# An attention and feed-forward layer: another order of projections, query transpositions, weight sums and GpSimd's rotations

**Profiler page.** The page is one execution under the profiler, slowest core; times in us unless marked ns, Lnnn a source line. Parts: engine busy times, 40 slices in busy tenths (PEclk is TensorE's granted clock), DMA queues, the critical chain, the costliest instruction groups (busy, mean ns, idle before and its releaser), DMA issues.

```text
span 109.7 us, 2116 instructions
## 1 busy us (share of the span) xinstructions
PE 98.8 (90%) x681; PEld 80.3 (73%) x681; DVE 77.8 (71%) x195; ACT 66.8 (61%) x143; POOL 60.9 (56%) x99
## 2 busy tenths in 40 slices
PE   5979999839999999996999979999999999999910
PEld 2327867527989988885797969788878787899900
DVE  1089878998979799878397954384635774578882
ACT  5017465357795493839668794925567536786770
POOL 1000009681662696998989932507786444599830
PEclk9999999999999999999999999999999999999997
DMA  2899967400000000000000000000000000000334
GB/s 63 259 405 357 422 245 224 164 0 3 0 0 6 0 0 3 3 6 0 0 0 0 0 6 0 0 0 0 0 6 0 3 0 0 0 9 0 107 132 143
DMA packets 3644, 7.04 MB, mean 64 GB/s; under 512 B 1329, under 2 KB 2609, under 8 KB 3377
## 3 DMA queue, kind: packets, MB, share of 16 engines
q1 hardware_dynamic: 3488, 6.76, 17.4%
q10 hardware_dynamic: 144, 0.14, 0.5%
HBM read 5.85 MB, written 1.05 MB: 63 GB/s over the span
## 4 chain that ended last, share of the span: by engine, by line
PE 63%; POOL 12%; DVE 10%; DMA 5%; issue 4%; ACT 4%; POOLq 0%; DVEq 0%; ACTq 0%
PE bank L994 7%; DMA early<-early_dram 5%; PE middle L1035 5%; PE front L1035 5%; PE bank L1046 5%; PE middle L1046 5%; PE front L1046 5%; PE bank L906 4%; PE front L967 4%; PE bank L1035 4%; PE middle L978 4%; PE bank L916 4%; PE bank L1015 3%; POOL gu_lo L378 3%; PE bank L938 2%
## 5 line engine op out<-in xcount | busy, mean ns | idle before, releaser
L353 POOL TENSOR_TENSOR wqkv<-qraw,table 128x256 f32<-128x256 f32 x8 | 5.7, 716 | 23.6 <-DVE xT_lo L703 15.5
L994 PEld LDWEIGHTS bank<-vblk,prT 128*128 128x128 f32 x128 | 15.5, 191 | 2.2 <-issue 1.7
L994 PE MATMUL bank<-vblk,prT 128*128 128x34 f32 x128 | 16.4, 273 | 0.0
L388 POOL TENSOR_TENSOR hid_lo<-sh,hid_hi 128x512 fp32r<-128x512 f32 x7 | 9.0, 1291 | 6.7 <-ACT hid_hi L480 6.7
L732 DVE TENSOR_REDUCE nmax<-front 128x16 f32<-128x1024 f32 x8 | 9.8, 1222 | 2.7 <-PE front L967 2.7
L739 DVE TENSOR_TENSOR sh<-front,nmax 128x512 f32<-128x512 f32 x16 | 10.3, 686 | 0.3
L540 ACT ACTIVATE prT<-middle 128x512 f32<-128x512 f32 x16 | 9.5, 595 | 1.5 <-PE middle L978 1.3
L554 ACT ACTIVATE pr<-sh 128x512 f32<-128x512 f32 x16 | 10.1, 629 | 0.5 <-DVE sh L739 0.5
L978 PE MATMUL middle<-const,pr 128*128 128x128 f32 x64 | 9.7, 273 | 0.0
L1015 PE MATMUL bank<-wo,oT 128*128 128x256 f32 x32 | 8.8, 397 | 0.0
L967 PE MATMUL front<-kblk,qT 64*128 64x256 f32 x64 | 8.3, 379 | 0.5 <-ACT qT L459 0.5
(11 more groups left out here) (143 smaller groups left out, 266.5 us busy)
## 6 DMA issues: line engine op xcount, KB each, us to landing
ffn_mem<-gu_dram SPq DMA_DIRECT2D x1, 1408.0 KB, 8.7
xT_mem<-xT_dram SPq DMA_DIRECT2D x2, 512.0 KB, 6.4
xT_mem<-x_dram SPq DMA_DIRECT2D x1, 1024.0 KB, 4.9
out_dram<-ffn_mem SPq DMA_DIRECT2D x8, 128.0 KB, 1.7
ffn_mem<-dw_dram SPq DMA_DIRECT2D x1, 768.0 KB, 9.8
const<-const_dram SPq DMA_DIRECT2D x1, 451.5 KB, 6.6
wqkv<-wqkv_dram SPq DMA_DIRECT2D x1, 384.0 KB, 5.9
wo<-wo_dram SPq DMA_DIRECT2D x1, 256.0 KB, 7.7
```

Source lines behind the costliest of these rows:

```text
L994: last = mm(pv_bank[:, at:at + 2 * (HD + 1)], prT[:, k % 3, j, :], vblk[:, g // NT, kv, :, :], start=True, stop=True)
```

**Starting point.**

- median of three runs: 112.84 us (111.67 to 113.12)
- profiled execution: 111.46 us, span 109.7 us
- TensorE busy: 98.8 us, 90% of the span
- VectorE busy: 77.8 us, 71%
- ScalarE busy: 66.8 us, 61%
- GpSimd busy: 60.9 us, 56%
- TensorE busy from 15 to 25 us: 7.69 of 10 us
- TensorE busy from 25 to 37 us: 12.00 of 12 us
- TensorE busy from 37 to 52 us: 14.26 of 15 us

**Task.**

```python
imp = (gelu(x @ W1 + b1) @ W2 + b2)[..., 0]           # x: 2 x 512 x 256
idx = sort(top_k(imp, 64))                              # 64 keys of each sequence
k, v = split(take(x, idx) @ Wkv, 2)                     # 4 kv heads of 16
k, q = rope(k, idx), rope(x @ Wq, arange(L))            # 16 heads of 16
scores = q @ k.T * 0.25; scores[idx > position] = -1e9
attn = softmax(scores) * sigmoid(imp[idx])
x = layernorm(x + (attn @ v) @ Wo)
g, u = (x @ gate_w.T) * gate_s, (x @ up_w.T) * up_s     # 704 wide
x = layernorm(x + (silu(g) * u) @ down_w.T * down_s)
```

**Change tried.** TensorE transposes query tile 0 ahead of the last part of projection 4. Projections 5 and 6 come at step 0 and 7 at step 1, ahead of the transposition of tile 1; tile 2 is transposed at step 2 and later ones a step later than before. At step 3 the first weighing goes ahead of the scores of tile 2. ScalarE follows that order, copies out the selected values in VectorE's place, and starts splitting the feed-forward weights at step 2 (step 0 before). VectorE does three compare groups of the second sequence ahead of step 0 (two before). GpSimd's rotation 2 waits for no compare group; rotation 3 now waits for the selection matrices. GpSimd mixes normalisations and low pieces in another order. The weight sums are taken two at a time at steps 11, 13 and 15, and their flag has another bank and a later step.

```diff
-        QT_AT, NORM_LAG, OT_LAG, WO_LAG, LN_LAG, X1T_LAG = -3, 4, 5, 6, 6, 8
+        QT_AT, NORM_LAG, OT_LAG, WO_LAG, LN_LAG, X1T_LAG = -2, 4, 5, 6, 6, 8
...
-        SUMS_AT, FLAG_AT = 9, 15
+        SUMS_IN = {11: (0, 1), 13: (2, 3), 15: (4, 5)}
+        HIGHS_AT, FLAG_AT = 2, 16
...
-            for g in range(2):
-                rope(g)
-            pool.wait_ge(s_ahead, aheads(1, NT // 2 - 1))
+            rope(0)
+            rope(1)
             rope(2)
-            pool.wait_ge(s_ahead, aheads(1, NT - 1))
+            pool.wait_ge(s_S2, NT * NB)
             rope(3)
-            pool.wait_ge(s_S2, NT * NB)
             rope(4)
...
-            for piece in range(2):
-                gu_low(piece)
+            gu_low(0)
             norm1(1)
-            for piece in range(2, GU_PIECES):
-                gu_low(piece)
-            for g in range(2, G):
+            gu_low(1)
+            gu_low(2)
+            norm1(2)
+            gu_low(3)
+            dw_low(0)
+            norm1(3)
+            dw_low(1)
+            for g in range(4, G):
...
+            def take_values(b):
+
+                act.wait_ge(s_kc, b + 1)
+                act.wait_ge(s_ks1, b + 1)
+                act.wait_ge(s_ks2, b + 1)
+                act.activation(sel[:, b, V_AT:V_AT + KVW], sel_bank[:, V_AT:V_AT + KVW], ACT.Copy).then_inc(s_selv, 1)
...
             take_imp(1)
+            take_values(0)
+            take_qT(0)
             take_qkv(NT)
             gate_exp(0)
-            take_qT(0)
             for step in range(STEPS):
+                if step == 0:
+                    take_qkv(NT + 1)
+                    take_qkv(NT + 2)
+                elif step == 1:
+                    take_qkv(NT + 3)
+                    take_qT(1)
...
+                if step == 2:
+                    take_qT(2)
+                for j in SUMS_IN.get(step, ()):
+                    low_sum(j)
...
-                v.tensor_copy(sel[:, b, V_AT:V_AT + KVW], sel_bank[:, V_AT:V_AT + KVW]).then_inc(s_sel, 1)
...
             topk_own(1)
-            for c in range(NT // 2):
+            for c in range(NT - 1):
                 topk_ahead(1, c)
...
-                    for c in range(NT // 2, NT):
-                        topk_ahead(1, c)
+                    topk_ahead(1, NT - 1)
...
-                if 2 * g + X1T_LAG > FLAG_AT:
-                    pe.wait_ge(s_flag, 1)
...
+            qT_mm(0)
             qkv_mm(NT, (1,))
-            qT_mm(0)
...
                 if step == 0:
                     scores(0)
-                if NT + 1 + step < G:
-                    qkv_mm(NT + 1 + step)
-                if step == 0:
+                    qkv_mm(NT + 1)
+                    qkv_mm(NT + 2)
+                elif step == 1:
+                    qkv_mm(NT + 3)
                     qT_mm(1)
-                k = step - PT_LAG
-                if 0 <= k < NHT:
-                    probs_T(k)
-                if step == COUNTS_AT:
+                    probs_T(0)
+                    scores(1)
+                elif step == 2:
                     for c in range(NT):
                         count_mm(1, c)
-                g = tile_at(step, SCORES_AT)
-                if g is not None and g > 0:
-                    scores(g)
+                    qT_mm(2)
+                elif step == 3:
+                    probs_T(1)
+                    weigh(0)
+                    scores(2)
+                    select(1)
+                else:
...
                     pe.wait_ge(s_lo_sum, SUMS)
-                    pe.wait_ge(s_x1lo, SUMS_AFTER)
-                    mm(sel_bank[0:1, 0:SUMS], ones, lo_sums[:, :], start=True, stop=True).then_inc(s_flagp, 1)
+                    pe.wait_ge(s_sh, NHT)
+                    mm(flag_bank[0:1, 0:SUMS], ones, lo_sums[:, :], start=True, stop=True).then_inc(s_flagp, 1)
```

More of the change, by code:

```diff
@@ L193, in layer_kernel @@
         names = """warm xhi xlo xhi1 xlo1 wqkv_hi wqkv_lo gu_hi gu_lo dw_hi dw_lo lo_sum flagp flag identb ones eps half h hT impb imp ownp impc ahead counts rank S2 eg eg1 gate
-            qkv qraw qc qs qr qTp qT selp sel kc ks1 ks2 krep kT kblk gatem vblk maskT
+            qkv qraw qc qs qr qTp qT selp sel selv kc ks1 ks2 krep kT kblk gatem vblk maskT
             scores nmax sh pr prTp prT pv rden o oTp oT wo y1 st1 mv1 ve1 rs1 nm1 x1 x1Tp x1T x1lo
@@ L198, in layer_kernel @@
         (s_warm, s_xhi, s_xlo, s_xhi1, s_xlo1, s_wqkv_hi, s_wqkv_lo, s_gu_hi, s_gu_lo, s_dw_hi, s_dw_lo, s_lo_sum, s_flagp, s_flag, s_identb, s_ones, s_eps, s_half, s_h, s_hT, s_impb, s_imp, s_ownp, s_impc, s_ahead, s_counts, s_rank, s_S2, s_eg, s_eg1,
-         s_gate, s_qkv, s_qraw, s_qc, s_qs, s_qr, s_qTp, s_qT, s_selp, s_sel, s_kc, s_ks1, s_ks2, s_krep, s_kT,
+         s_gate, s_qkv, s_qraw, s_qc, s_qs, s_qr, s_qTp, s_qT, s_selp, s_sel, s_selv, s_kc, s_ks1, s_ks2, s_krep, s_kT,
          s_kblk, s_gatem, s_vblk, s_maskT, s_scores, s_nmax, s_sh, s_pr, s_prTp, s_prT, s_pv, s_rden, s_o,
@@ L224, in layer_kernel @@
         pv_bank, oT_bank, wo_bank, sel_bank = bank[4], bank[5], bank[6], bank[7]
+        flag_bank = bank[1]
         def tok(g):
@@ L234, in layer_kernel @@
         SCORES_AT = -1
-        QT_AT, NORM_LAG, OT_LAG, WO_LAG, LN_LAG, X1T_LAG = -3, 4, 5, 6, 6, 8
+        QT_AT, NORM_LAG, OT_LAG, WO_LAG, LN_LAG, X1T_LAG = -2, 4, 5, 6, 6, 8
         GU_AT = NHT + 1
-        COUNTS_AT, PICK_AT, SELECT_AT, KEYS_AT, MASK_AT = 2, 2, 3, 4, 5
+        PICK_AT, KEYS_AT, MASK_AT = 2, 4, 5
         STEPS = 2 * (G - 1) + X1T_LAG + 1
         SUMS = GU_PIECES + DW_PIECES
-        SUMS_AT, FLAG_AT = 9, 15
+        SUMS_IN = {11: (0, 1), 13: (2, 3), 15: (4, 5)}
+        HIGHS_AT, FLAG_AT = 2, 16
         def tile_at(step, lag):
@@ L303, in values @@
             engine.wait_ge(s_gatem, b + 1)
+            engine.wait_ge(s_selv, b + 1)
             v4 = sel[:, b, V_AT:V_AT + KVW].rearrange("p (h d) -> p h d", d=HD)
@@ L416, in gu_low, with dw_low @@
                 low(gu_lo, gu, gu_hi, piece, GU_PIECES, s_gu_hi, s_gu_lo)
-            for piece in range(2):
-                gu_low(piece)
+            def dw_low(piece):
+                low(dw_lo, dw, dw_hi, piece, DW_PIECES, s_dw_hi, s_dw_lo)
+            gu_low(0)
             norm1(1)
-            for piece in range(2, GU_PIECES):
-                gu_low(piece)
-            for g in range(2, G):
+            gu_low(1)
[6 more added lines that the diff above has]
+            for g in range(4, G):
                 if g == G - 1:
@@ L427, in _ @@
                 norm1(g)
-                if g < 2 + DW_PIECES:
-                    low(dw_lo, dw, dw_hi, g - 2, DW_PIECES, s_dw_hi, s_dw_lo)
             for n in range(LOWS_BEFORE, NB * NI):
@@ L459, in take_qT @@
                 act.activation(qT[:, :, tok(g)], oT_bank[:, 0:D].rearrange("p (c t) -> p c t", c=DC), ACT.Copy).then_inc(s_qT, 1)
+            def take_values(b):
[3 more added lines that the diff above has]
+                act.activation(sel[:, b, V_AT:V_AT + KVW], sel_bank[:, V_AT:V_AT + KVW], ACT.Copy).then_inc(s_selv, 1)
             def gate_exp(b):
-                act.wait_ge(s_sel, 2 * b + 1)
+                act.wait_ge(s_sel, b + 1)
                 act.activation(eg[:, b:b + 1], sel[:, b, IMP_AT:IMP_AT + 1], ACT.Exp, scale=-1.0).then_inc(s_eg, 1)
@@ L523, in _ @@
             take_imp(1)
+            take_values(0)
+            take_qT(0)
             take_qkv(NT)
             gate_exp(0)
-            take_qT(0)
             for step in range(STEPS):
+                if step == 0:
[4 more added lines that the diff above has]
+                    take_qT(1)
                 g = tile_at(step, QT_AT)
-                if g is not None and g > 1:
+                if g is not None and g > 2:
                     take_qT(g)
-                if NT + 1 + step < G:
-                    take_qkv(NT + 1 + step)
-                if step == 0:
-                    take_qT(1)
                 k = step - PT_LAG
@@ L556, in _ @@
                     gate_exp(1)
-                if step < GU_PIECES:
-                    if step == 0:
+                if step == KEYS_AT:
+                    take_values(1)
+                piece = step - HIGHS_AT
+                if 0 <= piece < GU_PIECES:
+                    if piece == 0:
                         act.wait_ge(l_gu, 16)
-                    high(gu_hi, gu, step, GU_PIECES, s_gu_hi)
-                elif step < GU_PIECES + DW_PIECES:
-                    if step == GU_PIECES:
+                    high(gu_hi, gu, piece, GU_PIECES, s_gu_hi)
+                elif 0 <= piece < GU_PIECES + DW_PIECES:
+                    if piece == GU_PIECES:
                         act.wait_ge(l_dw, 16)
-                    high(dw_hi, dw, step - GU_PIECES, DW_PIECES, s_dw_hi)
-                if SUMS_AT <= step < SUMS_AT + SUMS:
-                    low_sum(step - SUMS_AT)
+                    high(dw_hi, dw, piece - GU_PIECES, DW_PIECES, s_dw_hi)
                 g = tile_at(step, X1T_LAG)
@@ L631, in keys @@
```

(44 more changed lines are left out.)

**After the run.** Run time went up by 3.2%.

The changed kernel takes 116.42 us (median; 114.91 to 117.03) against 112.94 us, a ratio of 1.032 with a 95% interval from 1.023 to 1.041: 3% slower. A second comparison gave 115.04 us against 112.97 us, 1.028 (1.010 to 1.046).

What follows compares the result with a forecast made beforehand. From 25 us on TensorE hardly stops, so its idle time was taken as what counts. Terms +0.5 - 1.0 - 0.6 = -1.1 us gave 111.7 us from 112.84, range 110.1 to 113.1.

Steps and rivals of the forecast that it cites:

- 0.5 us lost up to the second sequence's keys: Stage before the second sequence's key transposition: the new order was claimed to make it 0.5 us slower.
- in three places: TensorE idle from 25 us: 1.8 us at rotated query tile 2, 1.0 us at normalised tile 1, 0.6 us before weight sums.
- TensorE's wait for the first probabilities: After TensorE's projections end near 24 us: it was claimed to wait about 2.5 us for the first probabilities.
- priced at 1.0 us of VectorE: Two VectorE compare groups beside the free rotation 2: claimed cost 1.0 us together, from 0.34 against 0.88 us.
- Rotation 3's late start: GpSimd's rotation 3, behind the picks: starts near 31.1 us, takes 2.4 us; TensorE wants it about 1 us earlier.
- the hole of 1.8 us: TensorE's idle time at the transposition of rotated query tile 2: projections 5 to 7 were to fill it.
- the 0.65 us that VectorE was to get back: VectorE before the second sequence's keys: 0.15 us from the value copy and about 0.5 us of its own idle.
- The later gains: After the second sequence's keys: 1.0 us back at normalised tile 1 and 0.6 us back ahead of the weight sums.
- The 1.0 us wait: TensorE's wait at normalised tile 1: claimed to go, as GpSimd does one low piece first, ending about 1.65 us sooner.
- the 0.6 us ahead of the sums: TensorE's idle time before the weight sums: claimed to go with their own bank and slots in which ScalarE waited.
- The forecast's worst case: Compares and late rotation 3 cost 2.5 us, and sums ahead of exponentials hold up probabilities: 113.7 us; slower got 0.08.

**Why the prediction was wrong.**

The forecast was 111.7 us, a gain of 1.1 us, made of 0.5 us lost up to the second sequence's keys and 1.0 and 0.6 us gained later. With the clock held it became a loss of 3.5 us, 111.4 to 114.95 us.

**The main cause was not in the sum at all.** The change moves the transposition of query tiles 4 to 7 one step later. The forecast gave that move no price. At its new place each stands directly behind the transposition of an attention output, which uses the same bank, so TensorE must wait for ScalarE to copy that output out: 0.56 us of idle time, and 0.41 us instead of 0.22 for the pair of transpositions that follows, four times. One step earlier the copy had over 2 us of other products to hide behind. With those transpositions put into a free bank, and the order left alone, the kernel took 111.6 to 111.8 us: 3.25 us of the 3.5, of which the four rounds explain 3.0. The prediction started from the idle time that the kernel before had, in three places, as all that counts; this one is made by the new order and shows in no wait list of before. It was there to be read in the code: the wait on the output's copy is the line that keeps the two users of the bank apart, and the lag constant in the diff goes from -3 to -2. One of the four was put down to GpSimd's rotation 5 in the profile, which tile 4 does not need; ScalarE's copy ended 0.09 us before it, at 41.61 us.

**The order up to the second sequence's keys was priced in the right direction, too low.** Forecast: 0.5 us lost. In the trace with the free bank, whose first part is the changed kernel's with the clock held, the transposition of the second sequence's keys starts at 37.97 us against 36.71 before: 1.26 us. Before, then with the free bank (TensorE's wait for the first probabilities, the wait for rotation 3, the keys):

```profile
36.71 0.28 PE L947 MATMUL bank<-const,krep 64*128 64x64 f32 x2
```

```profile
26.93 0.66 PE L1004 MATMUL middle<-const,pr 128*128 128x128 f32 x4 [2.53 <-ACT pr L579]
...
34.80 0.44 PE L939 MATMUL bank<-const,qr 128*128 128x128 f32 x2 [0.72 <-POOL qr L366]
...
37.97 0.28 PE L973 MATMUL bank<-const,krep 64*128 64x64 f32 x2
```

The mechanism was the one named: GpSimd's rotation of query tile 2, no longer held back, runs beside two of the groups of compares by which VectorE finds the keys. It was priced at 1.0 us of VectorE and costs 1.38 (2.96 us against 1.58 with the rotation held until the third group is done). TensorE's wait for the first probabilities was forecast at about 2.5 us and is 2.53. Rotation 3's late start costs 0.72 us of idle TensorE where about 1 us was forecast. So the terms were near; the 0.5 us is not their sum. The new wait of 2.5 us and the 1 us for rotation 3, less the hole of 1.8 us that goes and the 0.65 us that VectorE was to get back, make 1.05 us. With rotation 2 held the same key transposition is at 36.60 us, 0.1 us ahead of before: everything lost in this stage is the free rotation, and the new order of projections only moves the old 1.8 us hole to another place.

That the price of the compares came near is in part luck. It was taken from the last compare of a group, 0.34 against 0.88 us, once for each group. Beside rotation 2 that instruction lost 0.20 us in one group and nothing in the other, where it started as the rotation ended; the other compares lost 1.19 us: 0.83, 0.55 and 0.76 us beside the rotation, 0.34, 0.34 and 0.27 with it held.

The Trainium skill, "SBUF — State Buffer", "Who interferes with whom", says that a VectorE instruction with two SBUF inputs contends with a GpSimd instruction that reads SBUF, and that a reduction (`tensor_reduce`) does not contend on trn2. The traces agree: a group's last compare, the one with two such inputs, took 0.88 us beside a rotation and 0.34 without, and the row maximum took 1.22 us beside a rotation in the kernel before and 1.21 us with GpSimd idle in the changed one. The row maximum reads PSUM here, so it is a weak test, and the two-input compares are only 0.20 us of the 1.38.

**The later gains came, with one term over-sized.** Forecast: 1.6 us, 1.0 from the normalisation and 0.6 from the weight sums. With the other order of normalisations and low pieces and the moved weight sums alone put into the kernel before, 0.9 us was gained in the times with the clock held and 1.2 us in the span (109.7 to 108.5). The 1.0 us wait went entirely. Of the 0.6 us ahead of the sums, 0.3 us came back as a wait for the output's copy, now behind two sums on ScalarE, and 0.2 us at the first feed-forward product. The forecast's worst case had the sums hold up the probabilities; no such wait of TensorE shows.

Put together: 1.26 + 3.25 - 0.9 = 3.6 us, against 3.5 measured.

The low clock is not what separates the kernels: the one before has it too, with 8 of 19 runs at 112.7 to 113.1 us and a clock of 0.971 to 0.985, and 11 at 111.3 to 111.8 us and 0.986 or more. It raises either kernel by about 1.5 us when it comes.

**What to carry to other kernels.**

When a step is moved later, list what else uses its buffer at its new place, and who empties it: a wait that does not exist in the profile before is found only in the semaphores. A transposition behind another one in the same bank costs the copy between them each time, here 0.75 us a round, and another bank took that away. The Trainium skill, "PSUM — Partial Sum Buffer", "Summary: rules for kernel authors", says of reading PSUM while a matmul runs to target a different bank, or at least a different quadrant. No run here tried other places in the same bank. And before an engine's work is set free to fill its idle time, look at which instructions of the other engines it will then run beside: a wait that seemed to hold GpSimd up for nothing saved VectorE's compares 1.4 us.

**What the runs showed of the hardware.**

- Behind 2.53 us of idle time TensorE's granted clock was 0.50 from 28.5 to 30.4 us in the changed kernel's profile (1.2 of the two levels 1.2 and 2.4 GHz), and the scores of one tile took 1.91 us. With the transpositions of query tiles 4 to 7 in a free bank the same wait of 2.53 us was followed, in the profiled run, by a clock that held, and the scores took 1.03 us. Both outcomes come from one program too: of five runs of the changed kernel side by side, three took 114.91 to 115.04 us at a mean clock of 0.989 to 0.994, two 116.40 and 117.82 us at 0.974 and 0.946. With the wait down to 1.15 us, by rotation 2 held, all four runs held it, at 0.989 to 0.999.
- An fp32 product of 128 by 128 by 128 was two instructions of 0.11 us each (18 products written into TensorE's wait were 36 instructions, 4.0 us from the first to the next group), where a transposition of the same size is one (four for the four of a half tile's probabilities). So a wait takes half as many products to fill as a count by transpositions suggests.
